# A graph layer and an attention layer on one Trainium2 core: narrower waits for the value tiles, the mean's multiples in two entries, and the gate made whole on ACT

## The chip, the cores and the metric

The kernel runs on one core of a Trainium2 (trn2) chip. The metric is the device time of one execution in microseconds (us). The engines are PE (TensorE), DVE (VectorE), ACT (ScalarE), POOL (GpSimd) and SP (SyncE), which here only issues transfers. Each engine runs its own queue in order; they wait for each other by semaphores.

## The reference, cut to what matters

Sixteen batches of 512 rows with 384 features go through two layers, all in float32.

```python
h = maximum(layernorm(x), 0)
# layer 1: graph attention, 12 heads of 32
hw = h @ W ; th = tanh(hw)                       # per head
a  = leaky_relu(th @ w_src + (th @ w_dst).T)     # 512 x 512 per head
p  = softmax(where(adj, a, -999))                # a row without an edge: the mean
f  = elu(concat_heads(p @ hw) + b)
gate = sigmoid(h @ H_w.T + H_b)                  # = 0.5 + 0.5 * tanh(z / 2)
x  = x + gate * f + (1 - gate) * h
# layer 2: dense attention, 6 heads of 64, mask from adj
h = maximum(layernorm(x), 0)
q, k, v = h @ Wq + bq, h @ Wk + bk, h @ Wv + bv
x = x + (softmax(q @ k.T / 8 + mask) @ v) @ Wf + bf
```

## The kernel before, in words

**Two stages.** `graph_phase` runs over the 16 batches and writes, for each, the raw numerators and denominators of the graph attention (`raw`), the mean over the rows (`hmean`), the normalized input (`h0`) and the gate to HBM scratch. `dense_phase` runs over the 16 batches again: it finishes layer 1 for a batch two ahead (`pre`), normalizes the next one (`f`), does the attention of the present one (`att`) and the end of the last one (`tail`). Batches 0 and 1 have layer 1 finished already in the graph stage; so `pre` exists for dense batches 0 to 13.

**The gate.** In the graph stage PE computes z for four tiles of 128 rows, ACT takes each with tanh of z/2 from PSUM to the SBUF tile `gate` (`gates`, L878 to L883), and SP stores it (`store_gate`). The other half of the sigmoid, times 0.5 plus 0.5, is done by POOL when the gate has come back from HBM (`half_gate`, L264 to L268).

**An entry.** In the dense stage the order of work is written out by hand: a batch has 12 entries e (three pairs of heads by four tiles of 128 rows), and in each every engine does its share in a fixed order. PE: the scores of entry e, then on even e two attention products (`attend`, L1751) of entries e - 6 and e - 5, then the turning of the probabilities of entry e - 4 (`turn_prob`, L1740, two halves: the first into the bank that ACT empties, the second into the bank that DVE empties), then what the tables name: the own query/key blocks, value tiles (`V_AT`: tile 0 at entry 2, 1 and 2 at entry 3, 3 at entry 5), transposes of h1 for the next batch (`TRANSPOSE_AT`: blocks 0 and 1 at entry 6, 2 at entry 7). ACT and DVE empty what PE makes at entry e in their entry e + 1, ahead of ACT's exponentials and behind DVE's row maxima.

**The value wait.** Products 0 to 3 of a pair of heads use the value tiles 0 to 3. With product 0 of each pair PE waits for all four tiles (L1756).

**The ring.** Three PSUM banks go round through 18 uses per batch (`ring_uses`, L1402). Each use waits for the emptying of the use three places before. Transposed block 1 of h1 comes three places behind query/key block 5, so it waits for that block's two splits, hi on ACT (L397) and lo on DVE (L409). Block 2 waits for block 0's splits.

**The end of layer 1 for `pre`.** ACT makes the mean's multiples, one per tile of rows (`lone_share`, L296), all four at entry 1 (`SHARE_AT`, L1454). POOL takes tile after tile through `gather` (L249: times the reciprocals L255, plus bias L258, plus the multiple L261), with the small `norm_rstd` between tiles 1 and 2. ACT takes the exponential (L306; tiles 0 and 1 at entry 3, 2 at entry 5, 3 at entry 8), DVE two operations of `elu` per tile (L331, L335; entries 4, 6 and 9), and POOL blends with the gate (`blend`, L275, L277). POOL's queue for one batch is: gather 0, 1, norm_rstd, gather 2, 3, `half_gate`, `add_bias` of the tail's residual (L1547), blend 0, 1, `make_mask` (L1537), blend 2, 3, `add_guest`.

**DVE at entries 4 to 6**, in order: row maxima, copy of probT, reciprocals, scaling of the context, `elu` of tiles 0 and 1, row maxima, lo splits of query/key block 4, copy, c_lo (L1882), row maxima, lo splits of block 5, copy, `elu` of tile 2.

Of the kernel before, what the change touches and what calls it, by code (L numbers as in the profile page):

```python
# [25 lines left out]
ALU = mybir.AluOpType  # L26
# [5 lines left out]
NT = N // P  # L32
# [84 lines left out]
class LayerEnd:  # L117
# [4 lines left out]
    def __init__(self, nc, ctx):  # L122
# [6 lines left out]
        def steps(name, per_batch):  # L129
            return Steps(sem(name), per_batch)  # L130
# [59 lines left out]
        self.hmean_in = Steps(sem("hmean_in"), 16)  # L190
        self.x1_out = Steps(sem("x1_out"), 16)
        self.adj_in = Steps(sem("adj_in"), 16)
        self.gate_done = steps("gate_done", NT)
        self.share_done = steps("share_done", NT)
        self.feat_done = steps("feat_done", 3 * NT)
        self.ex_done = steps("ex_done", NT)
# [64 lines left out]
    pool.tensor_tensor(feat, feat, le.guest[:, t], ALU.add).then_inc(le.feat_done.sem, 1)  # L261


def half_gate(pool, le, b):  # L264
    pool.wait_ge(le.gate_in.sem, le.gate_in.done(b, 16))
    pool.sem_inc(le.alone_pool, 1)
    for t in range(NT):
        pool.tensor_scalar(le.gate[:, t], le.gate[:, t], 0.5, 0.5, ALU.mult, ALU.add).then_inc(le.gate_done.sem, 1)  # L268


def blend(pool, le, b, t):

    pool.wait_ge(le.gate_done.sem, le.gate_done.done(b, t + 1))
    pool.wait_ge(le.elu_done.sem, le.elu_done.done(b, 2 * t + 2))
    pool.tensor_tensor(le.feat[:, t], le.feat[:, t], le.gate[:, t], ALU.mult).then_inc(le.x1_done.sem, 1)  # L275
    pool.wait_ge(le.x1_done.sem, le.x1_done.done(b, 2 * t + 1))
    pool.tensor_tensor(le.feat[:, t], le.feat[:, t], le.h0[:, t], ALU.add).then_inc(le.x1_done.sem, 1)  # L277
# [189 lines left out]
def graph_phase(nc, block, le, stored, x, adj, w, w_src, w_dst, h_w, h_b, parts, g_rows, x1,  # L467
                w_q, w_k, w_v, w_f, b_qkv, b_g):
    with ExitStack() as ctx:
# [6 lines left out]
        def steps(name, per_batch):  # L476
# [83 lines left out]
        th_done = steps("th_done", NT)  # L560
        hs_done = steps("hs_done", NT)
        z_ready = steps("z_ready", NT)
        gate_done = steps("gate_done", NT)
        hm_ready = steps("hm_ready", 1)
        hm_done = steps("hm_done", 1)
        thT_ready = steps("thT_ready", KT)
# [24 lines left out]
            + [(("rows", 0), (clip_done, 1), (qbrow_done, 2))]  # L591
            + [(("qbT", 0), (qb_done, 1))]

            + [(("z", t), (gate_done, t + 1)) for t in range(NT)]
            + [(("hm", 0), (hm_done, 1))]
        )
        assert len(front_uses) % 3 == 0
# [159 lines left out]

        @block.gpsimd
        def _(pool):
            for s in (rstd_done, le.rstd_done, le.mask_done, le.gate_done, le.feat_done, le.x1_done):  # L760
                pool.sem_inc(s.sem, s.credit)
            pool.memset(ident[:, :], 0.0).then_inc(const_made, 1)
            pool.memset(wsd[:, :, :], 0.0).then_inc(const_made, 1)
            pool.memset(hb32[:, :], 0.0).then_inc(const_made, 1)
            pool.wait_ge(const_made, 3)
            pool.affine_select(out=ident[:, :], in_=ident[:, :], compare_op=ALU.not_equal, fill=1.0,
                               base=0, pattern=[[-1, P]], channel_multiplier=1).then_inc(const_made, 1)
            pool.memset(minus_half[:, :], -0.5).then_inc(const_made, 1)
            pool.wait_ge(const_made, 5)

            def front_norm(f):

                pool.wait_ge(var_eps.sem, var_eps.done(f, 1))
                pool.wait_ge(h0_done.sem, h0_done.done(f, 0))
                pool.wait_ge(shift_done.sem, shift_done.done(f, 0))
                pool.tensor_tensor(rstd[:, :], mv[:, :, 1], minus_half[:, :], ALU.pow  # L776
                                   ).then_inc(rstd_done.sem, 1)

            def slot(att, f, tail, ahead):
                at = None if att is None else att.index  # L780
                if f is not None:
                    front_norm(f)
                if at == 2:
                    pool.wait_ge(le.consts_in, 16 * 2)
                    pool.tensor_scalar(le.bias1[:, :], le.bias1[:, :], 1.0, None, ALU.add).then_inc(le.bias_made, 1)
                    pool.wait_ge(le.bias_made, 1)
                if at in GATHER_AT:
                    for b, t in GATHER_AT[at]:
                        gather(pool, le, b, t)
                if at in (6, 12):  # L790
                    half_gate(pool, le, FIRST if at == 6 else SECOND)
                if at in BLEND_AT:
                    for b, t in BLEND_AT[at]:
                        blend(pool, le, b, t)
                if at == 9:
                    add_guest(pool, le, FIRST)
                if at == LAST - 1:
                    norm_rstd(pool, le, FIRST)
                if at == LAST:
                    pool.wait_ge(hm_ready.sem, hm_ready.done(att, 1))  # L800
                    clear_rest(pool, le)

            graph_slots(slot)

        @block.scalar
        def _(act):
# [2 lines left out]
                act.dma_start(le.bias1[:, :], b_g.rearrange("(o n) -> o n", o=1).broadcast_to([P, D])  # L809
                              ).then_inc(le.consts_in, 16)  # L810

            for s in (adj_cast, h0_done, hi_done, adjT_done, cshi_done, th_done, hs_done, gate_done,
                      hm_done, thT_done, qbrow_done, grow_done, qb_done, oT_done, raw_done):
                act.sem_inc(s.sem, s.credit)
            for s in (le.h1_done, le.share_done, le.ex_done, le.hi_done, le.qk_hi):
# [62 lines left out]
            def gates(f):  # L878
                act.wait_ge(gate_out.sem, gate_out.done(f, 0))
                for t in range(NT):  # L880
                    act.wait_ge(z_ready.sem, z_ready.done(f, t + 1))
                    act.activation(gate[:, t], gate_bank(f, t)[:, 0:D], ACT.Tanh, scale=0.5
                                   ).then_inc(gate_done.sem, 1)  # L883

            def mean(f):
                act.wait_ge(hmean_out.sem, hmean_out.done(f, 0))
# [98 lines left out]
        def _(pe):  # L985
# [113 lines left out]
            def slot(att, f, tail, ahead):  # L1099
# [6 lines left out]
                for pr in range(PAIRS):  # L1106
                    if att is not None:
                        if pr == 0:
                            pe.wait_ge(h2_done.sem, h2_done.done(att, 2))
                        if (att.index, pr) == (0, 1):  # L1110
                            pe.wait_ge(gate_done.sem, gate_done.done(att, 2))
                        pe.wait_ge(oT_done.sem, oT_done.done(att, pr - 1))
                        for m in range(NT):
                            for a in range(2):
                                h = 2 * pr + a
                                n = 8 * pr + 2 * m + a
                                pe.wait_ge(prob_done.sem, prob_done.done(att, n + 1))
                                pe.matmul(ps_o[pr % 2][64 * a:64 * a + GE + 1, :],  # L1118
                                          h2[att.parity][:, m, h], prob[:, n % 8],
                                          start=m == 0, stop=m == NT - 1).then_inc(prob_used.sem, 1)  # L1120
# [195 lines left out]
def dense_phase(nc, block, le, stored, x, parts, x1, rdn_rows, adj, b_f, out):  # L1316
    with ExitStack() as ctx:
# [133 lines left out]
        STATS_AT = {0: (0, 1), 1: (2, 3)}  # L1451
        SHIFT_AT = 2
        NORM_AT = {3: (0, 1), 4: (2, 3)}
        SHARE_AT = {1: (0, 1, 2, 3)}  # L1454
        EXP_AT = {3: (0, 1), 5: (2,), 8: (3,)}
        ELU_AT = {4: (0, 1), 6: (2,), 9: (3,)}
        END = Batch(0, NBATCH - 1)
# [71 lines left out]
        def _(pool):  # L1529
# [19 lines left out]
            def slot(att, f, tail, pre):  # L1549
# [5 lines left out]
                if pre is not None:  # L1555
                    gather(pool, le, pre, 2)
                    gather(pool, le, pre, 3)
                    half_gate(pool, le, pre)
                if tail is not None and tail.index < LAST:
                    add_bias(tail)  # L1560
                if att is not None and att.index == LAST:
# [121 lines left out]
        def _(pe):  # L1683
# [67 lines left out]
            def attend(b, n):  # L1751

                g, m = n // NT, n % NT
                if m == 0:
                    pe.wait_ge(ctx_done.sem, ctx_done.done(b, g))
                    pe.wait_ge(v_done.sem, v_done.done(b, NT))  # L1756
                for a, evacuated in enumerate((probT_act, probT_dve)):
                    h = 2 * g + a
                    pe.wait_ge(evacuated.sem, evacuated.done(b, n + 1))
# [227 lines left out]
```

## Time and profile before

| | us |
|---|---|
| median of 3 runs | 1858.51 |
| lowest, highest | 1857.59, 1858.52 |
| the profiled execution | 1860.71 |
| its span | 1858.4 |
| granted TensorE clock, mean | 0.993 of full speed |

The graph stage takes about the first 800 us, the dense stage about the last 1000. A row of a timeline has the start in us, the duration in us, the engine, the line of the kernel, the operation, output and inputs, the shapes and the count of merged instructions, and in brackets the idle time of the engine before it with what ended it. "issue" stands where the view found no releaser. A row of the waits has the waiting engine, tile and line, the releaser, and the total in us, the times and the longest. PE is TensorE's matmul, PEld its weight load.

### The profile page before, as it was taken

Reading aid. Unit: us, or ns where it says so; the run is one execution under the profiler, and the core shown is the slowest. Engines: PE = TensorE matmul, PEld = TensorE weight load, DVE = VectorE, ACT = ScalarE, POOL = GpSimd, SP = SyncE. Lnnn points to the kernel's source line nnn. Section 1 sums busy time; section 2 is a strip of 40 time slices with the busy share of each in tenths; the row PEclk is TensorE's granted clock in tenths of the full one; section 3 lists DMA queues with packets and bytes.
Section 4 is the critical chain, followed back from the end, with each engine's and each line's share of the span. In section 5 each row is a group of like instructions: output and inputs, shape, how many; then the busy total and the mean of one; then the engine's idle time right before and its main releaser. Section 6 shows DMA issues by size and latency. Waiting matters only on the chain.

```text
span 1858.4 us, 30278 instructions
## 1 busy us (share of the span) xinstructions
PE 1764.9 (95%) x9360; PEld 1173.4 (63%) x9360; DVE 1492.8 (80%) x2973; ACT 1096.8 (59%) x2488; POOL 558.7 (30%) x622
## 2 busy tenths in 40 slices
PE   5999999999999999977999999999999999999999
PEld 4455555555555555535676777777777676777776
DVE  3888899999899998876777777787777777777765
ACT  4454545554454554526757666776677667667664
POOL 0000011111111111006535643563455355535210
PEclk9999999999999999988999999999999999999999
DMA  4333544334353343423432452345234424442221
GB/s 118 135 141 122 189 143 143 143 143 160 134 197 119 124 152 126 146 94 117 136 106 73 154 160 77 99 153 160 60 121 153 139 65 137 153 131 65 89 75 57
DMA packets 112323, 232.82 MB, mean 125 GB/s; under 512 B 13138, under 2 KB 75108, under 8 KB 112164
## 3 DMA queue, kind: packets, MB, share of 16 engines
q1 hardware_dynamic: 93444, 205.31, 32.4%
q10 hardware_dynamic: 18720, 25.58, 5.5%
q8 instruction: 76, 1.25, 0.3%
q14 instruction: 83, 0.68, 0.1%
HBM read 154.32 MB, written 63.95 MB: 117 GB/s over the span
## 4 chain that ended last, share of the span: by engine, by line
PE 78%; ACT 7%; issue 6%; DVE 5%; DMA 2%; ACTq 1%; POOL 1%; SPq 0%; DVEq 0%; POOLq 0%
PE g_ps_o L1118 18%; PE a_ps_f L1693 15%; PE g_ps_f L999 9%; PE a_ps_p L1747 9%; PE a_ps_o L1760 8%; PE a_ps_s L1736 4%; PE a_ps_s L1737 4%; DVE g_prob L1253 3%; PE a_ps_m L1693 3%; PE g_ps_t L1089 3%; PE g_ps_f L1068 2%; ACT a_half L397 1%; ACT a_guest L300 1%; PE g_ps_f L1007 1%; ACT g_thT L876 1%
## 5 line engine op out<-in xcount | busy, mean ns | idle before, releaser
L1253 DVE SCALAR_TENSOR_TENSOR g_prob<-g_g_all,g_qb,g_adjT 128x512 f32<-128x512 f32 x768 | 539.2, 771 | 59.8 <-PE g_ps_o L1118 57.7
L1630 ACT ACTIVATE a_prob<-a_prob,a_neg_max 128x512 f32<-128x512 f32 x384 | 274.4, 717 | 203.1 <-DVE a_neg_max L1851 201.9
L1118 PE MATMUL g_ps_o<-g_prob,g_h 128*33 128x512 f32 x1536 | 378.9, 602 | 8.7 <-DVE g_prob L1253 8.7
L1851 DVE CUSTOM_DVE_ANT_0 a_prob<-a_ps_s,a_mask 128x512 f32<-128x512 f32 x384 | 249.1, 685 | 72.4 <-PE a_ps_s L1737 70.5
L1747 PEld LDWEIGHTS a_ps_p<-a_ident,a_prob 128*128 128x128 f32 x1536 | 170.9, 141 | 110.5 <-issue 47.7
L1118 PEld LDWEIGHTS g_ps_o<-g_prob,g_h 128*33 128x33 f32 x1536 | 88.5, 111 | 239.9 <-issue 155.6
L1747 PE MATMUL a_ps_p<-a_ident,a_prob 128*128 128x128 f32 x1536 | 208.4, 277 | 12.1 <-ACT a_probT L1636 10.5
L1859 DVE COPY a_probT<-a_ps_p 128x512 f32<-128x512 f32 x192 | 132.0, 688 | 102.2 <-PE a_ps_p L1747 100.7
L1760 PE MATMUL a_ps_o<-a_probT,a_v 128*64 128x512 f32 x768 | 187.5, 609 | 25.4 <-issue 25.0
L776 POOL TENSOR_TENSOR g_rstd<-g_mv,a_minus_half 128x4 f32<-128x4 f32 x16 | 19.2, 1203 | 619.4 <-DVE g_mv L1173 610.3
L1736 PE MATMUL a_ps_s<-a_half,a_half 128*128 128x512 f32 x384 | 156.9, 409 | 7.2 <-DVE a_neg_max L1851 4.1
L921 ACT ACTIVATE g_raw<-g_ps_t 128x256 f32<-128x256 f32 x96 | 37.1, 387 | 201.4 <-PE g_ps_t L1089 201.1
L1737 PE MATMUL a_ps_s<-a_half,a_half 128*128 128x512 f32 x384 | 151.0, 393 | 0.0
L275 POOL TENSOR_TENSOR a_raw<-a_raw,a_gate 128x384 f32<-128x384 f32 x64 | 68.4, 1068 | 256.0 <-DVE a_raw L335 256.0
L1636 ACT ACTIVATE a_probT<-a_ps_p 128x512 f32<-128x512 f32 x192 | 113.1, 589 | 46.0 <-PE a_ps_p L1747 45.1
L1760 PEld LDWEIGHTS a_ps_o<-a_probT,a_v 128*64 128x64 f32 x768 | 48.2, 137 | 114.4 <-issue 106.0
L409 DVE SCALAR_TENSOR_TENSOR a_half<-a_ps_f,a_b_cols,a_half 64x512 fp32r<-64x512 f32 x130 | 97.4, 749 | 16.4 <-ACT a_half L397 12.8
L397 ACT ACTIVATE a_half<-a_ps_f,a_b_cols 64x512 fp32r<-64x512 f32 x130 | 88.4, 680 | 4.8 <-PE a_ps_f L438 2.4
L255 POOL TENSOR_TENSOR a_raw<-a_raw 128x384 f32<-128x384 f32 x64 | 58.4, 913 | 100.3 <-DMA a_raw<-raw_scratch 100.3
L1736 PEld LDWEIGHTS a_ps_s<-a_half,a_half 128*128 128x128 f32 x384 | 72.4, 189 | 20.9 <-issue 6.2
L1089 PEld LDWEIGHTS g_ps_t<-a_ident,g_oT 128*128 128x128 f32 x384 | 41.3, 140 | 68.8 <-issue 67.0
L1737 PEld LDWEIGHTS a_ps_s<-a_half,a_half 128*128 128x128 f32 x384 | 72.8, 189 | 9.9
(196 smaller groups left out, 3885.5 us busy)
## 6 DMA issues: line engine op xcount, KB each, us to landing
g_g_all<-g_rows_scratch SPq DMA_DIRECT2D x96, 512.0 KB, 6.0
raw_scratch<-g_raw SPq DMA_DIRECT2D x16, 794.0 KB, 3.5
a_raw<-raw_scratch SPq DMA_DIRECT2D x16, 794.0 KB, 6.0
g_xin<-x SPq DMA_DIRECT2D x16, 768.0 KB, 6.3
h_scratch<-g_h SPq DMA_DIRECT2D x16, 768.0 KB, 3.2
gate_scratch<-g_gate SPq DMA_DIRECT2D x16, 768.0 KB, 5.7
a_gate<-gate_scratch SPq DMA_DIRECT2D x16, 768.0 KB, 8.0
a_h<-h_scratch SPq DMA_DIRECT2D x16, 768.0 KB, 9.4
```

What stands on the lines that cost most here:

```text
L999: mm = pe.matmul(out, lhs, rhs, start=n == 0, stop=n == len(terms) - 1)
L1118: pe.matmul(ps_o[pr % 2][64 * a:64 * a + GE + 1, :], h2[att.parity][:, m, h], prob[:, n % 8], start=m == 0, stop=m == NT - 1).then_inc(pro ...
L1253: dve.scalar_tensor_tensor(out=prob[:, n % 8], in0=g_all[:, g_slot(b, pr) + a], scalar=qb[p][:, m, h:h + 1], in1=adjT[p][:, m], op0=ALU.ma ...
L1630: act.activation(tile, tile, ACT.Exp, bias=neg_max[:, h, t:t + 1], scale=-1.0, accum_out=den[:, h, t:t + 1]).then_inc(exp_done.sem, 1)
L1636: act.activation(probT[:, 2 * (n % 2)], ps_p[0][:, :], ACT.Copy).then_inc(probT_act.sem, 1)
L1693: mm = pe.matmul(out, lhs, rhs, start=n == 0, stop=n == len(terms) - 1)
L1736: pe.matmul(ps_s[a][:, :], q, le.k_twice[at][a][:, :], start=True, stop=False)
L1737: pe.matmul(ps_s[a][:, :], q, le.k_rest[at][a][:, :], start=False, stop=True).then_inc(score_ready.sem, 1)
L1747: mm = pe.transpose(ps_p[a][:, t * P:(t + 1) * P], prob[:, prob_slot(b, g, t, a), m * P:(m + 1) * P], ident[:, :])
L1760: pe.matmul(ps_o[64 * a:64 * a + AE, :], v[b.parity][:, m, AE * h:AE * (h + 1)], probT[:, 2 * (n % 2) + a], start=m == 0, stop=m == NT - 1 ...
L1851: dve.tensor_tensor_reduce(out=prob[:, prob_slot(b, g, t, a)], in0=ps_s[a][:, :], in1=mask[b.parity][:, t], scale=-1.0 / AE ** 0.5, scalar ...
L1859: dve.tensor_copy(probT[:, 2 * (n % 2) + 1], ps_p[1][:, :]).then_inc(probT_dve.sem, 1)
```

## The change

```diff
@@ class LayerEnd: the semaphore of POOL's half is gone
-        self.gate_done = steps("gate_done", NT)
@@ POOL
-def half_gate(pool, le, b):
-    pool.wait_ge(le.gate_in.sem, le.gate_in.done(b, 16))
-    pool.sem_inc(le.alone_pool, 1)
-    for t in range(NT):
-        pool.tensor_scalar(le.gate[:, t], le.gate[:, t], 0.5, 0.5, ALU.mult, ALU.add).then_inc(le.gate_done.sem, 1)
-
 def blend(pool, le, b, t):
-    pool.wait_ge(le.gate_done.sem, le.gate_done.done(b, t + 1))
+    if t == 0:
+        pool.wait_ge(le.gate_in.sem, le.gate_in.done(b, 16))
@@ graph stage
-        gate_done = steps("gate_done", NT)
+        tanh_done, gate_done = steps("tanh_done", NT), steps("gate_done", NT)
-            + [(("z", t), (gate_done, t + 1)) for t in range(NT)]
+            + [(("z", t), (tanh_done, t + 1)) for t in range(NT)]
@@ graph stage, POOL
-                if at in (6, 12):
-                    half_gate(pool, le, FIRST if at == 6 else SECOND)
@@ graph stage, ACT, gates(f)
                     act.activation(gate[:, t], gate_bank(f, t)[:, 0:D], ACT.Tanh, scale=0.5
-                                   ).then_inc(gate_done.sem, 1)
+                                   ).then_inc(tanh_done.sem, 1)
+                    act.wait_ge(tanh_done.sem, tanh_done.done(f, t + 1))
+                    act.activation(gate[:, t], gate[:, t], ACT.Copy, bias=0.5, scale=0.5).then_inc(gate_done.sem, 1)
@@ graph stage, PE, first batch
-                            pe.wait_ge(gate_done.sem, gate_done.done(att, 2))
+                            pe.wait_ge(tanh_done.sem, tanh_done.done(att, 2))
@@ dense stage
-        SHARE_AT = {1: (0, 1, 2, 3)}
+        SHARE_AT = {1: (0, 1), 3: (2, 3)}
@@ dense stage, POOL, slot
                     gather(pool, le, pre, 2)
                     gather(pool, le, pre, 3)
-                    half_gate(pool, le, pre)
@@ dense stage, PE, attend
                 if m == 0:
                     pe.wait_ge(ctx_done.sem, ctx_done.done(b, g))
-                    pe.wait_ge(v_done.sem, v_done.done(b, NT))
+                pe.wait_ge(v_done.sem, v_done.done(b, m + 1))
```

In words: the attention product of key block m waits for value tile m alone. ACT makes the mean's multiples of tiles 0 and 1 at entry 1 and those of tiles 2 and 3 at entry 3, there behind its copy of probT and ahead of the exponentials of `elu`. In the graph stage each tanh of the gate is followed by a copy with scale 0.5 and bias 0.5 on ACT, which waits for the tanh; PE's bank is released by the tanh, SP's store waits for the copy. POOL's half of the gate is gone from both stages, and the first blend of a batch waits for the transfer of the gate itself.

## Rows read from the trace of the kernel before

**Rows 1.** The page, part 1: engine, busy us, share of the span, instructions.
```profile
PE 1764.9 (95%) x9360; PEld 1173.4 (63%) x9360; DVE 1492.8 (80%) x2973; ACT 1096.8 (59%) x2488; POOL 558.7 (30%) x622
```

**Rows 2.** What PE waited for, 1000 to 1800 us.
```profile
PE a_ps_o L1760 <- issue: 21.6, 12, 1.8
PE a_ps_p L1747 <- ACT a_probT L1636: 7.4, 11, 1.0
PE a_ps_s L1736 <- DMA a_half<-a_half: 0.8, 2, 0.5
```

**Rows 3.** Timeline of PE, dense batches 0, 1 and 6, entry 6.
```profile
875.51 1.94 PE L1760 MATMUL a_ps_o<-a_probT,a_v 128*64 128x512 f32 x8 [1.23 <-issue]
...
936.45 3.50 PE L1760 MATMUL a_ps_o<-a_probT,a_v 128*64 128x512 f32 x8 [2.16 <-issue]
...
1253.42 1.94 PE L1760 MATMUL a_ps_o<-a_probT,a_v 128*64 128x512 f32 x8 [1.80 <-issue]
...
1256.66 0.60 PE L1700 MATMUL a_ps_f<-a_ident,a_h 128*128 128x128 f32 x4
```

**Rows 4.** Timeline of ACT, dense batch 6, entries 1 to 6.
```profile
1227.89 2.12 ACT L300 ACTIVATE a_guest<-a_hmean,a_raw 128x384 f32<-128x384 f32 x4
...
1238.35 0.57 ACT L1636 ACTIVATE a_probT<-a_ps_p 128x512 f32<-128x512 f32 x1
...
1248.37 0.72 ACT L1630 ACTIVATE a_prob<-a_prob,a_neg_max 128x512 f32<-128x512 f32 x1 [1.60 <-DVE a_neg_max L1851]
...
1251.02 0.52 ACT L306 ACTIVATE a_guest<-a_raw 128x384 f32<-128x384 f32 x1
...
1252.83 0.49 ACT L1599 ACTIVATE a_v<-a_ps_f 128x384 f32<-128x384 f32 x1
```

**Rows 5.** Windows of PE, batch 1: stretch, length, busy (instructions), granted clock, DMA share, GB/s.
```profile
936.00:940.00 4.00, 3.55 (x9) 0.57 0.02 6
```

**Rows 6.** Timeline of DVE, dense batch 6, entries 2 to 6.
```profile
1234.83 0.69 DVE L1859 COPY a_probT<-a_ps_p 128x512 f32<-128x512 f32 x1
...
1244.84 0.55 DVE L331 SCALAR_TENSOR_TENSOR a_raw<-a_guest,a_raw 128x384 f32<-128x384 f32 x1
1245.42 0.56 DVE L335 SCALAR_TENSOR_TENSOR a_raw<-a_raw,a_h 128x384 f32<-128x384 f32 x1
...
1246.48 1.24 DVE L335 SCALAR_TENSOR_TENSOR a_raw<-a_raw,a_h 128x384 f32<-128x384 f32 x1
...
1253.15 1.53 DVE L409 SCALAR_TENSOR_TENSOR a_half<-a_ps_f,a_b_cols,a_half 64x512 fp32r<-64x512 f32 x2
1256.42 0.69 DVE L1859 COPY a_probT<-a_ps_p 128x512 f32<-128x512 f32 x1 [1.74 <-PE a_ps_p L1747]
```

**Rows 7.** Timeline of PE's weight loads, the turning at entry 3 of batch 6.
```profile
1234.93 0.42 PEld L1747 LDWEIGHTS a_ps_p<-a_ident,a_prob 128*128 128x128 f32 x4 [1.07 <-ACT a_probT L1636]
1235.57 0.42 PEld L1747 LDWEIGHTS a_ps_p<-a_ident,a_prob 128*128 128x128 f32 x4 [0.22 <-DVE a_probT L1859]
```

**Rows 8.** Timeline of POOL, dense batch 6.
```profile
1235.39 0.86 POOL L261 TENSOR_TENSOR a_raw<-a_raw,a_guest 128x384 f32<-128x384 f32 x1
1236.21 0.83 POOL L255 TENSOR_TENSOR a_raw<-a_raw 128x384 f32<-128x384 f32 x1
...
1238.90 1.94 POOL L268 TENSOR_SCALAR a_gate<-a_gate 128x384 f32<-128x384 f32 x4
1240.81 3.91 POOL L1547 TENSOR_TENSOR a_res<-a_res,a_bf_all 128x384 f32<-128x384 f32 x4
1246.12 1.18 POOL L275 TENSOR_TENSOR a_raw<-a_raw,a_gate 128x384 f32<-128x384 f32 x1 [1.41 <-DVE a_raw L335]
```

**Rows 9.** Timeline of ACT, a batch of the graph stage.
```profile
489.20 0.49 ACT L882 ACTIVATE g_gate<-g_ps_f 128x384 f32<-128x384 f32 x1 [1.24 <-PE g_ps_f L999]
...
491.29 0.49 ACT L888 ACTIVATE g_hmean<-g_ps_f 128x384 f32<-128x384 f32 x1 [1.20 <-PE g_ps_f L999]
```

More of the change, by code:

```diff
@@ L759, in _ @@
         def _(pool):
-            for s in (rstd_done, le.rstd_done, le.mask_done, le.gate_done, le.feat_done, le.x1_done):
+            for s in (rstd_done, le.rstd_done, le.mask_done, le.feat_done, le.x1_done):
                 pool.sem_inc(s.sem, s.credit)
@@ L810, in load_consts @@
                               ).then_inc(le.consts_in, 16)
-            for s in (adj_cast, h0_done, hi_done, adjT_done, cshi_done, th_done, hs_done, gate_done,
+            for s in (adj_cast, h0_done, hi_done, adjT_done, cshi_done, th_done, hs_done, tanh_done, gate_done,
                       hm_done, thT_done, qbrow_done, grow_done, qb_done, oT_done, raw_done):
```

## The prediction

> **What bounds the kernel now.** I read the page's engine totals first. PE is busy 95% of the span, DVE 80% [rows 1]. Such totals hide where PE stands still, so the next view is who PE waited for in 800 us of the dense stage. Three entries matter [rows 2]: the attention product (L1760) waits 12 times for 21.6 us in all with the releaser given as "issue", the turning of probabilities (L1747) 11 times for 7.4 us on ACT's probT, and the scores twice for 0.8 us on the key-doubling transfer. The rest of PE's time there is work that the change leaves alone.
>
> The 1.80 us waits are the value wait. PE's row has the product starting at 1253.42 after 1.80 us of idleness [rows 3]; ACT's copy of value tile 3 starts at 1252.83, lasts 0.49 and ends at 1253.32 [rows 4]. Program order says the same: product 0 stands at entry 6, value tile 3 is computed at entry 5 and ACT copies it only behind that entry's query/key splits. So "issue" hides a wait on ACT. Batches 0 and 1 have it too, 1.23 and 2.16 us [rows 3]; all 14 are batches for which ACT also has a blend to prepare. In batch 1 the eight product instructions take 3.50 us instead of 1.94, and the granted clock of that stretch is 0.57, thus partly the 1.2 GHz level, right after the stall [rows 3, 5].
>
> **Part 1, the value wait.** Product 0 will need tile 0 and product 1 tile 1, which ACT copies at entries 3 and 4. The direct gain is bounded by the stall: 1.80 us in each of batches 2 to 13. What is late next? After products 0 and 1 and one turn PE transposes h1 for the next batch, at 1256.66 for block 1 [rows 3]. That bank is the one of query/key block 5, so it waits for DVE's split (L409), which ends at 1253.15 + 1.53 = 1254.68 [rows 6]. Without the stall PE is there at 1256.66 - 1.80 = 1254.86. It just fits: DVE stands 0.13 us (0.18 less a hand-over of 0.05, from DVE's end 1235.52 to PE's 1235.57 [rows 6, 7]) ahead of PE, where it had 1.93. And DVE has no idle time between its first `elu` at 1244.84 and that split, so whatever lengthens DVE's chain D us there costs the change D - 0.13 us of its 1.80.
>
> **Part 2, the mean's multiples.** Before, ACT makes all four at entry 1, in 2.12 us [rows 4]. Two fewer there is about 1.0 us, and the 0.64 to 1.07 us that L1747 waits at 1234.93 looks like the gain [rows 2, 7]. But L1747 has two halves. The second, at 1235.57, is released by DVE's copy that ends at 1234.83 + 0.69 = 1235.52 [rows 6, 7]. DVE's splits ahead of that copy don't wait for the multiples, so the second half stays where it is and I take 0 (bounds: 0 and 0.64 x 12 = 7.7 us). The key-doubling transfers start about 1 us earlier, which should clear the 0.8 us of [rows 2].
>
> At entry 3 the two multiples come behind ACT's copy that starts at 1238.35 and ends near 1238.9 [rows 4]. With four in 2.12 us, tile 2's is ready near 1239.4. ACT does 1.0 us more there. Ahead of entry 5's exponentials, at 1248.37, it stands idle for 1.60 us, waiting for DVE [rows 4]; that hides it, so I take 0. Without that cover it would be up to 1.0 us in each of 14 batches. **POOL is another matter.** Its queue is in order. The addition of tile 2's multiple (L261), now at 1235.39, must wait to about 1239.5. Tile 3 follows: 0.82 us to L255 (1235.39 to 1236.21) and 2.69 to the end of its three operations (1236.21 to 1238.90) [rows 8], thus 1243.0.
>
> **Part 3, `half_gate` leaves POOL.** It gives back 1.94 us in each dense batch [rows 8]; alone it is worth nothing, since POOL waits for DVE behind it. With part 2 the bias additions (L1547, four in 3.91 us) start at 1243.0 instead of 1240.81 and end near 1246.9 instead of 1244.72. DVE's four `elu` operations start at 1244.84. Before, POOL was idle when they began. Now it has two bias additions left, and then the blend, which the first `elu` has released. POOL's operations will alternate with all four.
>
> What that costs, the rows show once per batch. L331 and L335 take 0.55 and 0.56 on tile 0; L335 on tile 1, at 1246.48, just after POOL's L275 has started at 1246.12 (itself 1.18 us long), takes 1.24 [rows 6, 8]. That is 0.68 to 0.69 for one block. Of the four `elu` operations one is blocked today. In the new order the second, third and fourth are blocked surely and the first by chance, so two or three more than today: D = 2 x 0.69 = 1.4 at least and 3 x 0.69 = 2.1 at most in this pattern; 0 if POOL never gets between them. I take 1.6, nearer the lower end, since a bias addition is due to end about where the first `elu` starts. Then the split ends at 1254.68 + 1.6 = 1256.28, PE's transpose is at 1256.33 instead of 1256.66, and the batch gains **0.33 us**, not 1.80. Behind it PE is again the later one: DVE's own next row, the copy at 1256.42 after 1.74 us of idleness [rows 6], finds DVE free at 1256.28.
>
> The Trainium skill ("SBUF — State Buffer", "Who interferes with whom") says of just such a pair, a DVE instruction with two SBUF inputs and a GpSimd instruction that reads SBUF, that whichever issues second fully blocks until the first is finished. The 1.24 agrees with a block. By the whole length of a bias addition, 3.91 / 4 = 0.98 for each block, D would be above 2 and the sum near no change.
>
> **Part 4, the gate on ACT in the graph stage.** 64 more ACT operations of 128x384, SBUF to SBUF. The nearest rows are L306, same shape and SBUF to SBUF, at 0.52 [rows 4], and the tanh itself at 0.49 from PSUM [rows 9]; I take 0.52. Between two tanh ACT waits 1.24 us for PE and after the last 1.20 us up to the mean's copy [rows 9]. A copy and its wait for the tanh (some 0.1 us, twice the 0.05 of the hand-over above) fit twice over: cost 0. PE's bank is released by the tanh itself, SP's store of the gate comes later in SP's queue behind other stores. If nothing hid them, 64 x 0.6 = 38 us. POOL's 2 x 1.94 us in this stage are off the path. Fewer semaphores: 0.
>
> **Sum.** Batches 2 to 13: 12 x 0.33 = 4.0. Batch 0: 1.23, as it has no bias addition and DVE has spare time. Batch 1: 0.33 and the 3.50 - 1.94 = 1.56 of slow clock, 1.9. Transfers 0.8. Together **7.9 us**. The profiled execution took 1860.71 us (span 1858.4), 2.2 above the median of 1858.51; the same difference from the median gives **1850.6**.
>
> **The rivals.**
> (a) *The collision does not happen or is cheap* (POOL gets through before 1244.84, or DVE keeps its turn). Then the stall goes whole: 12 x 1.80 + 1.23 + 2.16 + 1.56 + 0.8 = 27.4, giving 1831. For: DVE's remaining 0.13 us is then just enough. Against: the 1.24 row. Chance 0.20.
> (b) *Full block*: D of 2.1 to 2.3, each batch loses 0.2 to 0.3, 12 x 0.25 = 3.0 against the 3.9 of the other terms: about 1857.6, no change. Chance 0.18. The Trainium skill's rule above comes out here.
> (c) *Slower*: POOL is late enough to block one more DVE operation in the chain, c_lo (two SBUF inputs) at entry 6. D = 4 x 0.69 = 2.8; PE is at 1257.53 instead of 1256.66, 12 x 0.87 = 10.4 lost, less 3.9: 1865. It decides from D = 1.93 on, and shows as slower from D = 2.6. Against: POOL would have to be some 1 us later still than worked out here. Chance 0.10.
> (d) *The multiples pay as well* (0.64 per batch more): 1843. Against: DVE's half at 1235.57. Chance 0.03.
> The forecast has 0.49.
>
> **How the numbers follow.** About 0.2% (3.7 us) can be told from no change here. Faster: the forecast but for its tail at D near 1.95 (0.46), (a) and (d): 0.69. Same: (b) and that tail, less some: 0.20. Slower: (c) and a bit of (b): 0.11. The range runs from (a)'s 1831 less 1.5 to (b)'s end, 1858.5; outside it is (c). The forecast's own range is 1845 to 1856.
>
> **What would show it.** Right: no 1.80 us idle before L1760 at entry 6, but PE idle before L1700, released by DVE's L409, of about 1.5 us; L331 and L335 at entry 4 mostly near 1.2 instead of 0.55; POOL's L261 waiting some 4 us for ACT's L300; L1747's second half still released by DVE; the graph stage as long as before. Wrong: L331 at 0.55 and batches 1.8 us shorter (a), batches longer than before (c), ACT's mean copy in the graph stage without idle time before it (part 4).

## The result, and the profile after

| | us | span | clock |
|---|---|---|---|
| before, median of 4 | 1858.05 (1855.79 to 1858.52) | | |
| after, median of 4 | 1843.68 (1842.63 to 1845.81) | | |
| profiled execution after | 1842.63 | 1840.8 | 0.994 |

The ratio of after to before is 0.9929, 95% interval 0.9915 to 0.9943. That is 13.2 us less, and the two medians differ by 14.4, where 7.9 were forecast. The median is 6.9 us under the forecast, inside the range, and in the direction that had the largest chance. It is 1.3 us below the forecast's own range of 1845 to 1856.

The page's engine totals, to be read against [rows 1]: ACT has 64 instructions and 33 us more (the gate's copies), POOL 64 and 31 us less, and DVE, whose instructions are the same, is 7.8 us busier.

```profile
PE 1761.6 (96%) x9360; PEld 1174.5 (64%) x9360; DVE 1500.6 (82%) x2973; ACT 1129.7 (61%) x2552; POOL 528.1 (29%) x558
```

What PE waited for after the change, 1000 to 1780 us (engine, tile, line, releaser, us in all, times, longest). Line numbers are 7 or 8 lower than before: L1760 is now L1752, L1747 L1739, L1700 L1692, L409 L402, L331 and L335 L324 and L328, L1859 L1851, L261 L260, L275 L268, L1547 L1540.

```profile
PE a_ps_f L1692 <- issue: 10.6, 11, 1.0
PE a_ps_p L1739 <- DVE a_probT L1851: 9.5, 12, 0.9
PE a_ps_p L1739 <- ACT a_probT L1628: 0.2, 1, 0.2
```

Against [rows 2] the product's 1.8 us waits are gone. In their place stands a wait of 1.0 us of the second h1 transpose, once a batch, and the turning waits about as long as it did (0.8 us a time, before 0.7), now for DVE where it had waited for ACT.

The timeline of PE, batch 6, entry 6, against [rows 3]:

```profile
1240.37 2.01 PE L1752 MATMUL a_ps_o<-a_probT,a_v 128*64 128x512 f32 x8
1242.31 1.09 PE L1739 MATMUL a_ps_p<-a_ident,a_prob 128*128 128x128 f32 x8
1243.24 0.60 PE L1692 MATMUL a_ps_m<-a_ident,a_h 128*128 128x128 f32 x4
1244.80 0.63 PE L1692 MATMUL a_ps_f<-a_ident,a_h 128*128 128x128 f32 x4 [0.96 <-issue]
```

The timeline of DVE, batch 6, against [rows 6]; its first two rows are from the turning at entry 3:

```profile
1223.64 0.69 DVE L1851 COPY a_probT<-a_ps_p 128x512 f32<-128x512 f32 x1
1224.36 0.16 DVE L352 SCALAR_TENSOR_TENSOR a_shift<-a_mv,a_rstd 128x4 f32<-128x4 f32 x1
...
1233.65 1.05 DVE L324 SCALAR_TENSOR_TENSOR a_raw<-a_guest,a_raw 128x384 f32<-128x384 f32 x1
1234.73 1.25 DVE L328 SCALAR_TENSOR_TENSOR a_raw<-a_raw,a_h 128x384 f32<-128x384 f32 x1
1235.90 0.55 DVE L324 SCALAR_TENSOR_TENSOR a_raw<-a_guest,a_raw 128x384 f32<-128x384 f32 x1
1236.48 1.26 DVE L328 SCALAR_TENSOR_TENSOR a_raw<-a_raw,a_h 128x384 f32<-128x384 f32 x1
1237.66 0.68 DVE L1843 CUSTOM_DVE_ANT_0 a_prob<-a_ps_s,a_mask 128x512 f32<-128x512 f32 x1
...
1243.17 1.53 DVE L402 SCALAR_TENSOR_TENSOR a_half<-a_ps_f,a_b_cols,a_half 64x512 fp32r<-64x512 f32 x2
```

And that of POOL, against [rows 8]:

```profile
1227.82 0.87 POOL L260 TENSOR_TENSOR a_raw<-a_raw,a_guest 128x384 f32<-128x384 f32 x1 [3.68 <-ACT a_guest L293]
...
1231.31 4.24 POOL L1540 TENSOR_TENSOR a_res<-a_res,a_bf_all 128x384 f32<-128x384 f32 x4
1236.12 1.21 POOL L268 TENSOR_TENSOR a_raw<-a_raw,a_gate 128x384 f32<-128x384 f32 x1 [0.56 <-DVE a_raw L328]
```

DVE's split ends at 1243.17 + 1.53 = 1244.70, and PE's transpose starts at 1244.80, 0.10 later: the wait that "issue" hides here is the one for DVE. The four `elu` operations took from 1233.65 to 1237.66, 4.01 us. Before, they took from 1244.84 to 1247.65, 2.81 us (the last of these is the start of DVE's next row). So D, the lengthening of DVE's chain, is 1.20 us. Two of the four run beside POOL's bias additions, which last until 1235.55, and take 1.05 and 1.25; the third, from 1235.90, runs at its own 0.55, since POOL has run dry and its next operation starts only at 1236.12; the fourth is blocked by that operation, the blend's first, as it was before.

**Where the 13.2 us come from.** The same PE instruction can be followed in both traces, row by row, and the difference of its starts grows wherever time is won. For batch 7, entry 6, it is 1314.26 - 1302.25 = 12.01 at the last row ahead of the product, and then: product 1316.46 - 1302.57 = 13.89, turning 1318.33 - 1304.52 = 13.81, second transpose 1319.70 - 1307.01 = 12.69. So a batch wins 1.88, loses 0.08 in the product (2.02 instead of 1.94; it now waits inside for DVE's copy of turned probabilities) and 1.12 at the transpose. That is 0.66 to 0.69 in each of batches 2 to 13 but one (0.35 in batch 11, whose product loses 0.40), 7.7 us in all.

Over these twelve batches the difference grows by 10.1 us, from 7.5 to 17.6. The other 2.4 us come at rows between, mostly at scores that had waited for the key-doubling transfer: 1.1 us ahead of batch 4's product, at most 0.5 in any other batch and none in some. At two of the same rows (1113.46 and 1302.15 in before) e3 below, which has no edit to them, gains 0.6 us and loses 0.7. So this part is not shown to be the change's.

Batch 1 brings 2.22 + 1.50 - 1.12 = 2.6: its stall is gone, and so is the slow clock, the window of 929 to 933 us being granted 1.00 where [rows 5] had 0.57. Batch 0 brings 1.3 at the product (its start 875.51 - 870.66 = 4.85 earlier, the row ahead 3.54) and gives 0.8 of it back before: its turning waits 1.33 us for ACT where it had waited 0.51.

From 807 us to the end the difference grows from 4.3 to 17.6. These 13.3 us agree with the 13.2 of the ratio. The 4.3 in front can't be put down to the change. 1.8 of them are there at the first matmul (12.17 instead of 13.94), and in the traces of the kernels below that matmul stands at 11.7 to 12.1 in some and at 13.6 to 14.0 in others, whatever was edited. 1.5 come in the graph stage, where e5, whose graph stage is that of before, gains 1.2. 1.0 comes between 804 and 807 us, and e1, which has no edit there either, has it too.

### The profile page after: what moved, and what is told of

Its sections match the earlier page's. It is cut to its first block, busy times and chain, and to the rows that moved or that the text cites. A ratio compares the mean times of both kernels' runs of the same rounds, so it can differ in the third digit from the quotient of the medians.

```text
span 1840.8 us, 30358 instructions
## 1 busy us (share of the span) xinstructions
PE 1761.6 (96%) x9360; PEld 1174.5 (64%) x9360; DVE 1500.6 (82%) x2973; ACT 1129.7 (61%) x2552; POOL 528.1 (29%) x558
## 4 chain that ended last, share of the span: by engine, by line
PE 83%; DVE 5%; issue 5%; ACT 4%; DMA 1%; POOL 1%; ACTq 0%; SPq 0%; DVEq 0%; POOLq 0%
PE g_ps_o L1111 18%; PE a_ps_f L1685 15%; PE g_ps_f L992 10%; PE a_ps_p L1739 9%; PE a_ps_o L1752 9%; PE a_ps_s L1728 4%; PE a_ps_s L1729 4%; PE a_ps_m L1685 4%; DVE g_prob L1246 3%; PE g_ps_t L1082 3%; PE g_ps_f L1061 2%; PE g_ps_f L1000 1%; ACT g_thT L867 1%; ACT g_h L834 1%; PE a_ps_m L1692 1%
## 5 line engine op out<-in xcount | busy, mean ns | idle before, releaser
L1739 PEld LDWEIGHTS a_ps_p<-a_ident,a_prob 128*128 128x128 f32 x1536 | 171.8, 141 | 109.6 <-issue 50.3
L1739 PE MATMUL a_ps_p<-a_ident,a_prob 128*128 128x128 f32 x1536 | 208.2, 277 | 14.8 <-DVE a_probT L1851 12.3
L1851 DVE COPY a_probT<-a_ps_p 128x512 f32<-128x512 f32 x192 | 132.1, 688 | 77.1 <-PE a_ps_p L1739 75.3
L1752 PE MATMUL a_ps_o<-a_probT,a_v 128*64 128x512 f32 x768 | 187.2, 606 | 0.4 <-DVE a_context L1868 0.4
L268 POOL TENSOR_TENSOR a_raw<-a_raw,a_gate 128x384 f32<-128x384 f32 x64 | 68.4, 1068 | 216.6 <-DVE a_raw L328 216.6
L402 DVE SCALAR_TENSOR_TENSOR a_half<-a_ps_f,a_b_cols,a_half 64x512 fp32r<-64x512 f32 x130 | 97.4, 750 | 14.9 <-ACT a_half L390 11.4
L1752 PEld LDWEIGHTS a_ps_o<-a_probT,a_v 128*64 128x64 f32 x768 | 47.6, 136 | 89.4 <-issue 87.6
L260 POOL TENSOR_TENSOR a_raw<-a_raw,a_guest 128x384 f32<-128x384 f32 x64 | 62.2, 971 | 98.2 <-ACT a_guest L293 95.5
L1728 PEld LDWEIGHTS a_ps_s<-a_half,a_half 128*128 128x128 f32 x384 | 72.7, 189 | 17.2 <-DVE a_neg_max L1843 4.0
```

What stands on the lines that cost most here:

```text
L1728: pe.matmul(ps_s[a][:, :], q, le.k_twice[at][a][:, :], start=True, stop=False)
L1739: mm = pe.transpose(ps_p[a][:, t * P:(t + 1) * P], prob[:, prob_slot(b, g, t, a), m * P:(m + 1) * P], ident[:, :])
L1752: pe.matmul(ps_o[64 * a:64 * a + AE, :], v[b.parity][:, m, AE * h:AE * (h + 1)], probT[:, 2 * (n % 2) + a], start=m == 0, stop=m == NT - 1 ...
L1851: dve.tensor_copy(probT[:, 2 * (n % 2) + 1], ps_p[1][:, :]).then_inc(probT_dve.sem, 1)
```

## The experiments

The theory (A): the value wait is worth its whole stall, but the multiples at entry 3 push POOL's bias additions into DVE's `elu` operations, and DVE then releases PE's transpose late; `half_gate` leaving POOL takes part of that back. The rival (B): something else replaces the stall, such as PE's own order or the bank's turn, and the multiples are harmless or useful. A third question is whether the multiples' split is worth anything by itself. Each time is the median of 4 executions, for e3 and e5 of 10, and each ratio is to executions of the kernel before taken beside them, whose medians were 1857.6 to 1859.6.

| run | median, us | ratio to before, 95% |
|---|---|---|
| e1 value wait alone | 1832.34 | 0.9856 (0.9842 to 0.9871) |
| e2 multiples alone | 1907.92 | 1.0258 (1.0238 to 1.0279) |
| e3 gate alone | 1856.24 | 0.9987 (0.9977 to 0.9997) |
| e4 after, multiples undone | 1829.52 | 0.9844 (0.9828 to 0.9860) |
| e5 after, gate undone | 1858.27 | 1.0002 (0.9992 to 1.0012) |
| e6 after, bias additions later | 1841.48 | 0.9912 (0.9898 to 0.9927) |
| e7 after, multiples at entry 2 | 1827.87 | 0.9840 (0.9825 to 0.9855) |
| e8 e7 and DVE's copy first | 1819.08 | 0.9793 (0.9779 to 0.9808) |
| e9 e4 and DVE's copy first | 1828.76 | 0.9846 (0.9829 to 0.9862) |
| e10 after, memset for the bias addition | 1828.91 | 0.9845 (0.9831 to 0.9860) |

**e1, the value wait alone.** On the kernel before:

```diff
                 if m == 0:
                     pe.wait_ge(ctx_done.sem, ctx_done.done(b, g))
-                    pe.wait_ge(v_done.sem, v_done.done(b, NT))
+                pe.wait_ge(v_done.sem, v_done.done(b, m + 1))
```

> The kernel before with the narrower value wait alone. Theory A (POOL's bias additions, moved onto DVE's elu, hold DVE up and with it PE's second transpose of h1): POOL keeps its old place, so the four elu operations at entry 4 still span 2.8 us, PE's idle time ahead of the second transpose is at most 0.2 us, and a batch gains 1.7 to 1.8 us: about 1834. Theory B (with the stall gone DVE's chain is met anyway, wherever POOL stands): the idle time of 0.96 us ahead of the transpose stays and the time is that of the whole change, about 1844.

It took 1832.34 against 1859.61 for before beside it, 27.3 us less: one line beats the whole change by 11 us. PE's waits in e1, 1000 to 1780 us, hold nothing at the product or at the transposes (the three longest rows):

```profile
PE a_ps_p L1747 <- ACT a_probT L1636: 7.2, 11, 0.8
PE a_ps_s L1736 <- DMA a_half<-a_half: 0.9, 2, 0.7
PE a_ps_p L1747 <- DVE a_probT L1859: 0.7, 1, 0.7
```

And its DVE and PE stand as closely as was worked out: the split ends at 1239.84 + 1.52 = 1241.36, the transpose starts at 1241.47, 0.44 behind the first one, as if it had waited for nothing.

```profile
1241.03 0.60 PE L1700 MATMUL a_ps_m<-a_ident,a_h 128*128 128x128 f32 x4
1241.47 0.62 PE L1700 MATMUL a_ps_f<-a_ident,a_h 128*128 128x128 f32 x4
```

**e2, the multiples alone.** On the kernel before:

```diff
-        SHARE_AT = {1: (0, 1, 2, 3)}
+        SHARE_AT = {1: (0, 1), 3: (2, 3)}
```

> The kernel before with the multiples in entries 1 and 3 alone; POOL still has its half of the gate, so the bias additions start about 1.9 us later than in the whole change and run beside all four elu operations. Theory A: the elu operations span 4.3 to 4.9 us instead of 2.8, ACT's exponentials behind them and its copy of value tile 3 come as much later, and PE, which waits for that copy here, loses 1.5 to 2.1 us in each of 14 batches: 1878 to 1886. Rival (the multiples are free or a gain): 1850 to 1858.

The direction holds, but 48 us were lost where 20 to 28 were expected. DVE's timeline has all four `elu` operations blocked, 4.79 us instead of 2.81, and c_lo (L1882) with 1.00 instead of its usual 0.75:

```profile
1261.41 1.01 DVE L331 SCALAR_TENSOR_TENSOR a_raw<-a_guest,a_raw 128x384 f32<-128x384 f32 x1
1262.46 1.25 DVE L335 SCALAR_TENSOR_TENSOR a_raw<-a_raw,a_h 128x384 f32<-128x384 f32 x1
1263.63 1.37 DVE L331 SCALAR_TENSOR_TENSOR a_raw<-a_guest,a_raw 128x384 f32<-128x384 f32 x1
1265.03 1.25 DVE L335 SCALAR_TENSOR_TENSOR a_raw<-a_raw,a_h 128x384 f32<-128x384 f32 x1
1266.20 0.68 DVE L1851 CUSTOM_DVE_ANT_0 a_prob<-a_ps_s,a_mask 128x512 f32<-128x512 f32 x1
...
1269.82 1.00 DVE L1882 SCALAR_TENSOR_TENSOR a_c_lo<-a_context,a_b_cols,a_c_hi 128x512 fp32r<-128x512 f32 x1
```

PE's timeline shows what was left out of the expectation. The stall ahead of the product is 3.7 us instead of 1.8, and behind it the product and the turning take 3.68 and 1.75 us instead of 1.94 and 1.09:

```profile
1271.98 3.68 PE L1760 MATMUL a_ps_o<-a_probT,a_v 128*64 128x512 f32 x8 [3.69 <-issue]
1275.60 1.75 PE L1747 MATMUL a_ps_p<-a_ident,a_prob 128*128 128x128 f32 x8
```

The window of these rows was granted half the clock, which is the 1.2 GHz level (stretch, length, busy, clock, DMA, GB/s):

```profile
1272.00:1276.00 4.00, 4.00 (x10) 0.50 0.00 0
```

Per batch that is 1.9 of stall and up to 1.7 + 0.7 of clock. The other batches vary (a product of 3.41 in batch 5). Batch 0 has the 1.23 us stall of before, so the 48 us fall on batches 1 to 13, 3.7 each.

**e3, the gate alone** (on before, the change's hunks for `half_gate`, `blend`, `tanh_done` and the copy on ACT).

> The kernel before with the gate made whole by ACT in the graph stage alone (POOL's half gone). Theory A and my step on the gate: the copies lie in ACT's waits for PE and POOL has nothing urgent behind its half, so within 1.5 us of before, about 1858. Rival (each fourth copy is on the path): 16 x 0.6, about 1868.

The ratio is 0.9987, its interval just short of 1: between 0.6 and 4.3 us faster. PE's waits in the dense stage from 1000 us on are those of before (19.9 us in 11 waits at the product, 1.8 each), and PE is as busy in the graph stage as it was: 715.16 us of 60 to 785 in e3 and 715.19 in the kernel after, 714.88 before. One place differs. In batch 1, where [rows 3] has a stall of 2.16 us and a product of 3.50, e3's trace has

```profile
934.78 1.94 PE L1752 MATMUL a_ps_o<-a_probT,a_v 128*64 128x512 f32 x8 [1.80 <-issue]
```

with the full clock in the windows around it. There e3's starts gain 1.9 us on those of before, most of the 2.4 that its ratio stands for. So the slow clock of batch 1 can go without the narrower value wait. That rests on one trace of each kernel.

The timeline of ACT in the graph stage, of the kernel after, against [rows 9]:

```profile
485.94 0.49 ACT L873 ACTIVATE g_gate<-g_ps_f 128x384 f32<-128x384 f32 x1 [0.68 <-PE g_ps_f L992]
486.46 0.53 ACT L876 ACTIVATE g_gate<-g_gate 128x384 f32<-128x384 f32 x1
...
488.03 0.49 ACT L881 ACTIVATE g_hmean<-g_ps_f 128x384 f32<-128x384 f32 x1 [0.70 <-PE g_ps_f L992]
```

The copy takes 0.53 and starts 0.03 after the tanh's end; ACT still waits 0.68 and 0.70 us for PE where it waited 1.24 and 1.20. The copies lie in time that ACT had spent waiting, and about half of it is used.

**e4, the change without its multiples** (`SHARE_AT = {1: (0, 1, 2, 3)}`) and **e5, the change without its gate part** (on before, the diffs of e1 and e2 together).

> The changed kernel with all four multiples back at entry 1. Theory A: POOL is through its bias additions before the elu starts, the four operations span 2.8 us or less, the idle time of 0.96 us ahead of PE's second transpose falls under 0.2 us: about 1834, 0.5% faster than the changed kernel. Theory B: the multiples at entry 1 cost PE their 0.64 us again or nothing, the 0.96 us stay: 1844 to 1852.

> The narrower value wait and the multiples in entries 1 and 3, with POOL's half of the gate left in place: the bias additions start 1.9 us later than in the whole change. Theory A: as in the run of the multiples alone, the four elu operations span 4.8 us (D of 2.0, against 1.2 in the whole change); PE's idle time ahead of the second transpose is 1.7 to 2.0 us instead of 0.96, a batch is as long as before: 1853 to 1860, and up to 20 us more if the granted clock falls after so long a stall. Theory B (D has nothing to do with where POOL stands): 1844 as the whole change.

e4 took 1829.52, 14.2 us less than the change and 4 less than expected: the multiples' edit costs half of what the value wait brings. PE's waits in e4 have nothing at the transposes, and the turning waits as it did before, now for ACT:

```profile
PE a_ps_p L1739 <- ACT a_probT L1628: 7.3, 11, 0.7
PE a_ps_p L1739 <- DVE a_probT L1851: 0.8, 1, 0.8
```

e5 took 1858.27, as long as before. So with the multiples at entry 3, `half_gate` on POOL costs 14.6 us, and without them its removal is worth the 2 to 3 us between e1 and e4 at most. DVE's four `elu` operations are blocked as in e2 (from 1242.52 to 1247.35, 4.83 us), and c_lo takes 1.02 instead of 0.75. PE's waits in e5, then its POOL additions, then its PE timeline:

```profile
PE a_ps_f L1700 <- issue: 14.9, 12, 1.2
```

```profile
1242.12 4.90 POOL L1547 TENSOR_TENSOR a_res<-a_res,a_bf_all 128x384 f32<-128x384 f32 x4
```

```profile
1249.37 2.69 PE L1760 MATMUL a_ps_o<-a_probT,a_v 128*64 128x512 f32 x8
...
1254.76 0.63 PE L1700 MATMUL a_ps_f<-a_ident,a_h 128*128 128x128 f32 x4 [1.24 <-issue]
```

Here the product is stretched by 0.75 as well, waiting inside for DVE's copy (1250.24 to 1250.93; the product's last pair starts at 1250.99). Followed row by row against e1, a batch loses 0.87 at the product and 1.40 at the transpose, 2.27 us, as much as the 2.0 at the `elu` and the 0.27 at c_lo. The four kernels line up by the head start that POOL's additions have on DVE's first `elu`:

| kernel | head start, us | `elu` span, us | D, us | lost at PE by its starts, us |
|---|---|---|---|---|
| before | 1244.84 - 1240.81 = 4.03 | 2.81 | 0 | value stall |
| e1 | 1231.51 - 1227.48 = 4.03 | 2.82 | 0 | 0 |
| after | 1233.65 - 1231.31 = 2.34 | 4.01 | 1.20 | 0.08 + 1.12 |
| e5 | 1242.52 - 1242.12 = 0.40 | 4.83 | 2.0 and 0.27 at c_lo | 0.87 + 1.40 |

**e6, the bias additions behind the mask.** Of the kernel after, POOL's entry:

```diff
-                if tail is not None and tail.index < LAST:
-                    add_bias(tail)
-                if att is not None and att.index == LAST:
-                    add_bias(att)
...
+                if tail is not None and tail.index < LAST:
+                    add_bias(tail)
+                if att is not None and att.index == LAST:
+                    add_bias(att)
```

> The changed kernel with POOL's bias additions moved behind the mask; nothing else. The multiples stay in entries 1 and 3. Theory A: no POOL operation stands beside the first elu operations at entry 4, they span 2.8 us or less, the idle time ahead of the second transpose is gone: 1829 to 1834. If the late multiples themselves (on ACT) were the cause: 1844 as the whole change.

A miss: 1841.48, 2 us better than the change and no more. Entry 4's first three `elu` operations are back at 0.55, 0.56 and 0.55, and the second transpose no longer waits. But the additions now run from 1243.90 to 1248.45, beside entry 6's `elu`, which take 0.93 and 1.24 instead of 0.56 each. PE's waits, then DVE's timeline of e6:

```profile
PE a_ps_m L1692 <- issue: 9.5, 12, 0.8
PE a_ps_p L1739 <- DVE a_probT L1851: 9.4, 12, 1.0
```

```profile
1245.36 0.93 DVE L324 SCALAR_TENSOR_TENSOR a_raw<-a_guest,a_raw 128x384 f32<-128x384 f32 x1
1246.33 1.24 DVE L328 SCALAR_TENSOR_TENSOR a_raw<-a_raw,a_h 128x384 f32<-128x384 f32 x1
...
1248.72 0.68 DVE L1827 TENSOR_TENSOR a_hT_lo<-a_ps_m,a_hT_hi 128x512 fp32r<-128x512 f32 x1
```

DVE's split of h1 block 0 ends at 1249.40, and PE's third transpose, which needs that bank, starts at 1249.50 after 0.79 us of idleness. The collision was moved by two entries, not removed. It does show that the wait goes where POOL's additions meet DVE's `elu`: the multiples stand at entry 3 as in the kernel after, and the wait ahead of the second transpose is gone.

**e10, the additions made short.** In the kernel after; this one leaves out the residual and the output bias of layer 2:

```diff
-                    pool.tensor_tensor(sums(b)[:, t], sums(b)[:, t], bf_all[:, :], ALU.add).then_inc(res_biased.sem, 1)
+                    pool.memset(sums(b)[:, t], 0.0).then_inc(res_biased.sem, 1)
```

> The changed kernel with POOL's four bias additions replaced by four memsets of the same tiles: they write SBUF and read nothing (the residual and the output bias of layer 2 are left out). If POOL's reading of SBUF is what blocks DVE's elu, the first two elu operations at entry 4 fall back to 0.55 us, only the blend still blocks one, and PE's idle time ahead of the second transpose falls from 0.96 to 0.3 us or less: 1830 to 1836. If writing blocks as well, the elu operations keep 1.05 and 1.25 us as long as the memsets last, and the time stays at 1840 to 1844 (less if the memsets are much shorter than the additions).

It took 1828.91, a little under what was expected, and PE waits only at the turning. POOL's memsets of e10 and DVE's `elu` in their place:

```profile
1227.61 1.50 POOL L1540 MEMSET a_res<- 128x384 f32 x4
```

```profile
1229.96 0.55 DVE L324 SCALAR_TENSOR_TENSOR a_raw<-a_guest,a_raw 128x384 f32<-128x384 f32 x1
1230.54 0.56 DVE L328 SCALAR_TENSOR_TENSOR a_raw<-a_raw,a_h 128x384 f32<-128x384 f32 x1
```

With everything else of the change in place, the multiples at entry 3 included, taking the additions away from that stretch takes the whole loss away. Whether a memset would block DVE too isn't shown: the memsets end at 1229.11, before the first `elu` starts at 1229.96.

**e7, e8, e9: what the multiples' split is worth.** e7 has `SHARE_AT = {1: (0, 1), 2: (2, 3)}`. e8 is e7 with DVE's copy ahead of its splits at entry 2, and e9 has that copy with all four multiples at entry 1:

```diff
-                    fronts(att, f, e - 1)
...
-                    if turned is not None:
+                    if turned is not None and e == 2:
+                        evacuate(*turned)
+                    fronts(att, f, e - 1)
+                    if turned is not None and e != 2:
```

> The changed kernel with the second two multiples at entry 2 instead of 3: ACT's splits at entry 2 are still 1 us earlier than before, and POOL gets tile 2's multiple in time. Theory A: as with all four at entry 1, 1828 to 1832. In the turning of the probabilities at entry 3 the second half still waits for DVE's copy, so the splitting of the multiples brings nothing over the four at entry 1. Rival (the split pays once POOL is out of the way): 0.6 us in each batch, 1820 to 1823.

> The run before with one more edit: at entry 2 DVE makes its copy of probT ahead of the four lo splits instead of behind them. If DVE's copy is what holds the second half of the turning at entry 3, both of its waits are gone now (0.65 and 0.2 us on the multiples at entry 1, 0.84 us in the changed kernel), and PE gains 0.8 to 1.1 us in each of 12 to 14 batches: 1814 to 1820. If not, 1830.

> All four multiples at entry 1, DVE's copy ahead of the splits at entry 2 (the run before, without the splitting of the multiples). ACT's half of the turning at entry 3 is then the only one that waits, 0.65 us as in the run with the multiples back. If the two releasers stand one behind the other, either edit alone brings little (splitting alone brought nothing but 0.1%, this one 0 to 0.4 us in a batch) and both together 0.6 us or more in a batch: 1824 to 1830, against 1819 for both.

e4, e7 and e9 are the same within their intervals (0.9844, 0.9840, 0.9846); e8 is another 8.8 us below e7. PE's waits of e7, then of e9, then of e8 (the longest row of each):

```profile
PE a_ps_p L1739 <- DVE a_probT L1851: 10.1, 12, 0.9
```

```profile
PE a_ps_p L1739 <- ACT a_probT L1628: 8.1, 11, 1.5
```

```profile
PE a_ps_s L1728 <- DMA a_half<-a_half: 2.0, 4, 0.7
```

Two releases stand one behind the other at the turning, ACT's and DVE's. Taking away either leaves the other's wait; only both give the 0.7 us per batch. e8 is the fastest kernel measured here: 1819.08, 2.1% under before and 24.6 us under the change.

## Why the prediction was right or wrong

**The value wait: right, and its size too.** e1 won 27.3 us where rival (a), the case without a collision, had 27.4 from nearly the same terms. That they agree so closely is in part luck: (a) counts 0.8 us of waits for transfers, and e1 still has 0.9 of them. The 0.13 us by which DVE stood ahead of PE was enough, by e1's rows. The idle time of [rows 3] slightly understates a stall: 1.80 us of idleness were 1.88 of shift between the traces, because PE's rows overlap when nothing stops them (in the kernel after the scores ahead of the product end at 1240.05 + 0.39 = 1240.44, and the product starts at 1240.37).

**The next limit: right.** PE's second transpose, released by DVE's L402, took the place of the stall in every batch, as "issue" (0.96).

**The multiples' gain: right at 0.** The second half of the turning was DVE's, as [rows 7] had it. e4 and e7, e9 and e8 show when it stops being 0: once DVE's copy comes first.

**The collision: the mechanism right, its size too large.** The term that failed is D = 1.6; it measured 1.20, below its lower bound of 1.4. Two steps went into it. First, the bias additions were put at 2.2 us later against DVE's chain, and were 4.03 - 2.34 = 1.69 later. The 0.5 between them is a DVE row that was not read. In the kernel before, at the turning of entry 3:

```profile
1235.55 0.72 DVE L359 SCALAR_TENSOR_TENSOR a_shift<-a_mv,a_rstd 128x4 f32<-128x4 f32 x1
```

The same operation takes 0.16 after. Before, it started while POOL's L261 was running [rows 8], and ended at 1236.27 with it (1236.25). The change leaves POOL idle there, waiting for ACT. So DVE's row maxima, ACT's exponentials and copy behind them, and the multiple for tile 2 all came about 0.5 us earlier than was assumed. The other runs bear it out: from 1000 to 1780 us the mean of this operation is 0.70 to 0.74 us in before, e1, e4 and e7, where POOL has its multiples in time, and 0.16 to 0.25 in the kernel after, e2, e5 and e6, where POOL waits for them. The same kind of block that cost time at entry 4 gave some back at entry 3. Second, the additions therefore ended at 1235.55, before the second `elu` did; POOL had to wait for it, and the third `elu` was free. Two additional blocks became 1.05 - 0.55 and 1.25 - 0.56, 0.50 + 0.69 = 1.19. The lower bound was wrong because it took both blocks at the full 0.69, while one that meets the rest of a POOL operation costs the rest. With D = 1.20 the prediction's own formula gives 1.80 - (1.20 - 0.13) = 0.73 a batch at entry 6, and 0.67 was measured: the hand-over from DVE to PE is 0.10 here, where the prediction had 0.05.

The Trainium skill ("SBUF — State Buffer", "Summary: rules for kernel authors") has the second of the two fully blocked until the first is done. The trace agrees on the block: the 0.16 us operation ended 0.02 us behind POOL's, and the fourth `elu` ended at 1237.74, 0.41 behind POOL's L268 (1236.12 + 1.21). Rival (b), which drew from it that each blocked `elu` pays for a whole POOL operation, was wrong on D: each paid 0.50 to 0.70, since it had begun partway through POOL's.

**The gate in the graph stage: right at 0** to the accuracy of e3. Its worth on POOL, put at nothing alone, was 1.9 us in batch 1 in e3's trace and 0.2 behind it. In combination it was 14.6 us by e5.

**Batch 0: half right.** Its stall went (1.3 for 1.23), but 0.8 came back at its turning, so about 0.5 is left. **Batch 1: right in kind**, 2.6 instead of 1.9: the slow clock was put at 1.56 and was 1.50, and the rest is the smaller D again and its stall of 2.16 us, which the prediction counted as if it were 1.80. **Transfers: 0.8 was forecast**, and the rows between the stalls brought 2.4 us, a part that is not shown to be the change's. **Sum.** 7.7 for entry 6 of batches 2 to 13, 2.4 between, 2.6 for batch 1 and 0.5 for batch 0 make 13.2, where the forecast had 4.0 + 0.8 + 1.9 + 1.2. 3.7 of the 5.3 us of the miss are in the term per batch, and so in D.

**Rivals.** (c), slower by all four `elu` and c_lo being blocked, is what e2 and e5 did: it needed POOL another 1.94 us later, which is just the `half_gate` that the change takes away. (d), the multiples paying as well, needed DVE's copy first. The measured 1843.68 stands almost on (d)'s 1843, and that is chance: e4 and e7 show that the multiples paid nothing. The signs named beforehand came in kind: PE idle ahead of its second transpose (0.96 where 1.5 was named), POOL's wait for the multiple (3.68, some 4), and three of the four `elu` operations lengthened.

## What to carry to other kernels

When a change moves work to a later entry, follow every queue that it feeds to the next place where two engines share a resource, and measure the head start there: 1.7 us less of it cost 1.2 us of a 1.9 us gain, and another 1.9 us less cost all of it. Time each part of a change alone before keeping the sum: here one line of three brought 27 us, and another took 14 back. Where a wait has two halves with two releasers, an edit on one of them shows nothing until the other is dealt with.

## What the runs showed of the hardware

- A DVE operation of 128x4, 0.16 us by itself, took 0.72 beside a POOL tensor_tensor, 0.56 extra, where the large ones paid 0.38 to 0.82. An `elu` operation of 128x384 took 0.93 to 1.37 instead of 0.55, and POOL's four bias additions 4.24 to 4.90 instead of 3.91: both sides pay.
- An ACT copy that waits for ACT's own tanh just ahead of it started 0.03 us after the tanh's end.
- The granted clock fell behind stalls of PE of 2.16 us (batch 1 before) and 3.7 us (e2), to 0.57 and 0.50 in the windows there, and not behind those of 1.80 (1.00 from 1253 to 1257 us before, and 1.94 for the product) or 0.96. In e2 a stall of 3.7 us thus cost up to 2.4 more behind it, which is why e2 lost 48 us and not 28.
- The length of a stall does not decide it alone. Where the graph stage ends, PE stands still for 3.3 us ahead of its products at 813.62 us and for 3.2 ahead of those at 825.09, and at 809.33 and 820.80 in the kernel after, the same places of the program. Behind the first stall and then behind the second, before had

```profile
814.00:816.00 2.00, 2.00 (x6) 0.50 0.04 8
826.00:828.00 2.00, 2.00 (x8) 1.00 0.00 0
```

and the kernel after had

```profile
810.00:812.00 2.00, 2.00 (x8) 1.00 0.03 8
822.00:824.00 2.00, 2.00 (x8) 0.50 0.00 0
```
